# The order of a weight tile's multiply and a slot's deviation on GpSimd, in the first stage of a two-layer gated kernel

### What does this kernel compute?

```python
x = x + tanh(g_xattn[0]) * xattn0(layernorm(x), token_ids, ctx)      # first stage
x = x + tanh(g_ffn[0])   * ffn0(layernorm(x), w_gate, w_up, w_down)  # second stage
x = x + tanh(g_xattn[1]) * xattn1(layernorm(x), ctx, ctx, gamma)
x = x + tanh(g_ffn[1])   * ffn1(layernorm(x), ...)

def xattn0(h, token_ids, Wg=ctx, Wu=ctx, Wd=ctx):     # one of 4 experts for each token
    g = silu(einsum('bsd,fd->bsf', h, Wg[e]))
    u = einsum('bsd,fd->bsf', h, Wu[e])
    return einsum('bsf,df->bsd', g * u, Wd[e])        # e = expert of the token

def quantize_w(w):                 # for ffn0's weights, in blocks of 32
    scale = exp2(floor(log2(blockmax(abs(w)))) - 2)
    return quantize_elem(w / scale) * scale
```

### What does the change do?

In each iteration GpSimd issues the multiply of the next weight tile ahead of the deviation of slot j + 3. It was behind it before. Nothing else is moved and no work is added or left out; the scatter and the gather still follow.

```diff
                 for j in range(SLOTS):
-                    if j + 3 < SLOTS:
-                        deviation(j + 3)
                     if j == SLOTS - 1:
                         scatter(j - 1)
                     if j in TILED and tile_at(j) + 1 < NT:
                         normal(tile_at(j) + 1)
+                    if j + 3 < SLOTS:
+                        deviation(j + 3)
                     if 0 < j < SLOTS - 1:
                         scatter(j - 1)
                     if j + HR < SLOTS:
                         gather(j + HR)
```

### What does the profiler show before the change?

The page is one execution under the profiler, slowest core; times in us unless marked ns, Lnnn a source line. Parts: engine busy times, 40 slices in busy tenths (PEclk is TensorE's granted clock), DMA queues, the critical chain, the costliest instruction groups (busy, mean ns, idle before and its releaser), DMA issues.

```text
span 972.1 us, 14969 instructions
## 1 busy us (share of the span) xinstructions
PE 888.7 (91%) x5010; PEld 422.3 (43%) x5010; DVE 649.9 (67%) x1094; ACT 416.7 (43%) x971; POOL 603.1 (62%) x550
## 2 busy tenths in 40 slices
PE   5999989968999999899999999988999999999980
PEld 4444444423444434454455455334545454544430
DVE  5797988758999997888888887971333333333412
ACT  4566666315555543666666654332212121211100
POOL 4587877448899997887777751124355555554340
PEclk9999999999999999999999999999999999999995
DMA  8488674492223334510003019869999999999878
GB/s 290 120 249 252 205 189 131 100 181 55 56 54 62 66 60 96 199 41 23 23 23 123 30 44 344 311 218 292 351 333 330 328 335 326 331 327 336 255 128 199
DMA packets 130858, 180.17 MB, mean 185 GB/s; under 512 B 75312, under 2 KB 75456, under 8 KB 130400
## 3 DMA queue, kind: packets, MB, share of 16 engines
q1 hardware_dynamic: 114112, 135.43, 44.9%
q0 software_dynamic: 16672, 43.79, 18.9%
HBM read 130.72 MB, written 35.48 MB: 171 GB/s over the span
## 4 chain that ended last, share of the span: by engine, by line
PE 48%; POOL 20%; issue 12%; ACT 6%; DMA 6%; DVE 6%; POOLq 0%; DVEq 0%; ACTq 0%; SPq 0%
PE PS L1729 10%; PE PS L1553 6%; PE PS L1524 6%; PE PS L1540 6%; PE PS L1747 6%; POOL ARENA L762 4%; POOL ARENA L769 4%; POOL XNT L691 3%; PE PS L1697 3%; PE PS L1447 3%; PE PS L1487 2%; DMA ARENA<-rows,idx 2%; PE PS L386 2%; PE PS L1431 2%; PE PS L1508 1%
## 5 line engine op out<-in xcount | busy, mean ns | idle before, releaser
L821 POOL TENSOR_TENSOR ARENA<-ARENA 128x512 f32<-128x512 f32 x128 | 130.6, 1044 | 41.3 <-DVE ARENA L1135 41.3
L1487 PE MATMUL PS<-SLAB,ARENA 128*128 128x512 bf16 x512 | 118.3, 386 | 11.6 <-DVE ARENA L1062 9.1
L1917 ACT ACTIVATE ARENA<-PS,ARENA 128x512 f32<-128x512 f32 x128 | 86.7, 685 | 38.1 <-DVE ARENA L1129 38.1
L2017 ACT ACTIVATE ARENA<-PS 128x192 f32<-128x192 f32 x48 | 15.9, 331 | 195.7 <-PE PS L1729 195.7
L1342 DVE TENSOR_TENSOR ARENA<-PS,ARENA 128x384 f32<-128x384 f32 x48 | 26.8, 558 | 105.0 <-ACT ARENA L2017 105.0
L861 POOL DMA_INDIRECT out<-ARENA,idx x32 | 45.7, 1429 | 63.3 <-DMA out<-ARENA,idx 48.8
L1487 PEld LDWEIGHTS PS<-SLAB,ARENA 128*128 128x128 bf16 x512 | 49.7, 99 | 77.6 <-issue 22.1
L854 POOL DMA_INDIRECT ARENA<-rows,idx x64 | 59.9, 935 | 36.7 <-issue 14.9
L1447 PE MATMUL PS<-CT,XNT 128*128 x152 | 70.2, 605 | 12.0 <-ACT XNT L1802 12.0
L1129 DVE TENSOR_REDUCE ARENA<-PS 128x2 f32<-128x1024 f32 x64 | 75.5, 1219 | 8.1 <-PE PS L1524 8.1
L1357 DVE TENSOR_SCALAR ARENA<-PS,ARENA 96x512 f32<-96x512 f32 x64 | 45.1, 743 | 50.8 <-issue 25.5
(11 more groups left out here) (282 smaller groups left out, 1752.8 us busy)
## 6 DMA issues: line engine op xcount, KB each, us to landing
SLAB<-in_L_ffn_w_gate SPq DMA_DIRECT2D x30, 384.0 KB, 19.0
SLAB<-in_L_ffn_w_up SPq DMA_DIRECT2D x30, 384.0 KB, 20.6
X<-in_L_ffn_w_down SPq DMA_DIRECT2D x14, 768.0 KB, 21.8
SLAB<-in_L_ffn_w_down SPq DMA_DIRECT2D x10, 768.0 KB, 21.6
CT<-in_L_ffn_w_gate SPq DMA_DIRECT2D x16, 384.0 KB, 18.4
CT<-in_L_ffn_w_up SPq DMA_DIRECT2D x16, 384.0 KB, 19.2
X<-in_ctx SPq DMA_DIRECT2D x4, 1024.0 KB, 8.1
XNT<-in_L_ffn_w_gate SPq DMA_DIRECT2D x16, 256.0 KB, 2.8
```

The source lines that it names most:

```text
L821: last = pool.tensor_tensor(prob[s % 4][:, h, :], prob[s % 4][:, h, :], rec[:, s % 4, h:h + 1].to_broadcast([P, D]), ALU.mult)
L1487: last = pe.matmul(bank(b), QT[:, par, k * P:(k + 1) * P], w[:, k, c * D:(c + 1) * D], start=(k == 0), stop=(k == KD - 1))
L1917: last = act.activation(prob[s % 4][:, h, :], bank(2 * (s % 2) + h), ACT.Exp, bias=nmax[:, s % 4, h:h + 1], accum_out=esum[:, s % 4, h:h + 1])
```

### How long did it take before?

| what | value |
|---|---|
| median of 3 executions | 973.14 us (972.37 to 976.75) |
| the profiled execution, its own time | 973.88 us |
| its span in the profile | 972.1 us |
| busy: PE, DVE, POOL, ACT | 91%, 67%, 62%, 43% of the span |
| PE: 19 products `y` of the first stage start | 36.28 to 187.61 us |
| POOL: two gathers in neighbouring slots start | 76.75 and 85.64 us, each 1.39 us |
| ACT: `measure` ends and `deviation` starts | 78.35 and 78.44 us |
| ACT: `square` starts after `normal` ended | 82.79 and 82.75 us |
| DVE: `pull` L984, L987 and L990 start | 75.51, 77.30 and 77.89 us |

### What did the forecast say?

The prediction took a ring over GpSimd and ScalarE to bound tiled slots at 8.9 us, with TensorE and GpSimd limiting the gain: 973.14 - 2.6 = 970.5 us, between 968.8 and 973.6.

### What happened to the run time?

The edit cost 1.7% of the run time.

| kernel | median, us | ratio to before | 95% interval |
|---|---|---|---|
| before | 974.94 (4 executions) | 1 | |
| with the change | 990.87 (4 executions, 988.49 to 995.06) | 1.0168 | 1.0134 to 1.0202 |

The change made the kernel slower by 1.7%. The profiled execution took 988.49 us, with a span of 986.8 us against 972.1 before. It was the fastest of the four, so its 14.7 us are a little less than the 15.9 us between the medians.

A forecast was written before the change was run, and what follows sets the result against it.

The forecast's parts named there:

- the ring: Slots with a weight tile: GpSimd's deviation and multiply, then ScalarE's square, y, normal_h and next measure, 8.9 us a round.
- TensorE's floor: First stage, slots 0 to 15: 8.39 us a slot, 125.85 us for fifteen, so at most 3.65 us less.
- The step that failed: GpSimd's moved deviation: ends some 4.3 us after the multiply's start, about when ScalarE finishes y, holding little up.
- the wrong sign: Deviation's first operation on GpSimd: 0.57 us beside VectorE's work, expected to shorten after the move.
- a GpSimd round of 8.5 us: GpSimd's deviation, multiply, scatter and gather: round of 8.9 us, expected to fall to about 8.5 us.
- The multiply against push: GpSimd's multiply beside VectorE's push: the earlier multiply moves away from the push, so mutual slowing was held unlikely.
- The way to the other side: VectorE and GpSimd slow each other in fifteen tiled slots: about 985 us; chance 0.05 of over 0.5% slower.
- the 2.6 us won: First stage: expected saving, some two thirds to three quarters of the bound set by TensorE.
- passes through whole: From the first stage's end, which starts the second stage: the whole 2.6 us saving reaches the kernel's total.

### Why was the prediction wrong?

The prediction was 970.5 us, within 0.5%; the change took 990.87 us against 974.94.

**The cause.** GpSimd's deviation, three operations on 128x1 numbers, was moved behind the 2.8 us multiply, and there it runs beside VectorE's push, pull, clamp and last multiply, which are 128x1536 wide. Each small operation ends just after an operation of VectorE's does, and takes its short time again where those are narrow or kept away. The three take 1.63 + 2.25 + 1.02 = 4.90 us instead of 0.57 + 0.57 + 0.27 = 1.41 us. GpSimd waits for no other engine in its round, so the round grew to 10.55 us, and seven slots went from 8.60 to 8.90 us to 10.50 to 10.56. ScalarE's `normal_h` waited 2.50 us for the late deviation in such a slot, and TensorE's `y` behind it up to 2.09 us. When VectorE was made to wait until the deviation was done, with the new order and all work kept, the kernel took 973.48 us, a ratio of 1.0000 (0.9967 to 1.0033) to the kernel before. When VectorE's wide operations were cut to 32 columns, the new order ran all fifteen slots in 125.85 us, against 127.13 us for the old order with the same cut.

The Trainium skill, SBUF — State Buffer, section "Who interferes with whom", describes such a hold: a VectorE instruction with two SBUF inputs and a GpSimd instruction that reads SBUF exclude each other, whoever comes first keeps the port for its whole instruction, and "Issue order, not op shape, decides who blocks." The trace agrees for push and the multiply: a push that started during the multiply ended 1.6 us after the multiply's end in three different alignments (84.37 after 82.75 us and 100.84 after 99.23 us before, 76.00 after 74.37 us with the change), and a push that met no multiply takes 1.76 us.

**What binds a slot before.** The prediction had a ring of deviation, multiply, square, y, normal_h and measure at 8.9 us. That holds: with VectorE's operations cut and the old order kept, the first deviation operation fell from 0.57 to 0.24 us and the three slots that the ring then set took 8.55 us instead of 8.90, while GpSimd sat idle for 2.0 us a round and so didn't set them.

**What could be won.** The prediction put TensorE's floor at 8.39 us for a slot, 125.85 us for fifteen. The new order without the wide operations took exactly that. The bound was right; the change alone doesn't reach it while VectorE's wide operations stand beside the deviation.

**The step that failed.** The prediction said: "The deviation then ends some 4.3 us after the multiply's start, about when ScalarE has finished y, so it should hold little up." It ended 7.96 us after it (71.58 to 79.54 us), 2.5 us after ScalarE had finished its y, and held up all that follows there. The 4.3 us added the deviation's old duration behind the multiply, but a duration on GpSimd in this stage depends on what VectorE does at that moment. The old profile already showed it: the first operation took 0.57 us beside VectorE's last multiply and 0.23 us where VectorE was idle, the scatter 2.41 us beside push and pull and 1.09 us beside a reduction, and push 4.09 us beside a multiply. For the first operation the prediction used this with the wrong sign: it expected it to shorten at the new place, and a GpSimd round of 8.5 us. The first operation became 1.63 us, and the round 10.55 us.

**The multiply against push.** The prediction said that the multiply moves away from the push. In the seven long slots it didn't: the pushes there took 2.26 to 3.01 us before and 3.32 to 3.34 us with the change, 4.6 us more in all. Elsewhere it did: the three pushes that took 4.09 us took 1.75 us, and all sixteen together fell from 47.5 to 40.5 us. So the loss isn't the pushes' own time; it is what GpSimd's deviation takes beside them.

**The way to the other side.** The prediction named the right mechanism, VectorE and GpSimd slowing each other, at 985 us, and held it unlikely. Its size was one more microsecond in fifteen slots, less the 2.6 us won. Measured were 11.8 us in seven slots and 1.3 us in three, less 2.07 us by which the first `y` came sooner, and a term that it lacked: in three slots behind TensorE's longer waits (2.09 instead of 0.9 us) the granted clock fell to 1.2 GHz for a while. A `y` took 5.39 instead of 3.70 us; two of the three falls reached the slot times, 3.4 us. With these waits filled by two unread products in each of the seven long slots every `y` took 3.69 or 3.70 us, the fifteen slots took 142.55 instead of 145.95 us, and the kernel took 987.34 us. That the 985 us came near the total is luck: neither the slots nor the terms were those.

**That it passes through whole.** The loss did: 14.43 us at the end of the stage, 14.7 us in the span. For a gain it wasn't shown. With VectorE's work cut and the new order the stage ended 4.0 us sooner, and the total stayed at 975.36 us, against 974.69 us for the kernel before; why is open.

### What carries over to other kernels?

Before moving an operation on GpSimd, lay it at its new time beside VectorE's timeline, and price it by what VectorE runs there; here a chain of three short operations suffered most, as each waited for one wide operation or more. The scatter lost 1.3 us beside push and pull, where the three small operations lost 3.5 us beside push, pull, the clamp and the last multiply, so in this kernel the scatter was the better neighbour. A duration that changes with its neighbours in the old trace is a warning that the sum can't be made from it.

### What was not expected of the hardware?

- A GpSimd operation on 128x1 numbers that takes 0.57 us alone took 2.25 us: it outlasted pull and also the whole clamp behind it (77.82 to 78.38 us), with 0.03 us between the two on VectorE. With the change 11 of its 19 executions took 2.25 us.
- An added wait on VectorE, 1.97 us in most slots with a tile, took away all of the loss: VectorE had most of that time to spare (three slots grew to 9.5 to 9.7 us), and GpSimd had none.
- In three of the six slots in which TensorE stood idle for 2.09 us ahead of `y`, its granted clock fell to 1.2 GHz for some 3.4 us of the following work (an estimate from the 1.69 us by which each `y` grew); with 0.9 us of idle time in the same slots, and with 1.70 us in two slots of the kernel in which VectorE waits, it didn't.
